# A 64x32 array shape for mask and products, and a new order of stages

### What does this kernel compute?

```python
x = L0_attn_x                                   # (8, 512, 128)
xn = _layernorm(x)
x = x + attention(xn, ...) + windowed_stack(xn, ...)

# windowed_stack: DEPTH 6, HEADS 16, DIM_HEAD 64, WINDOW 32
for i in range(DEPTH):
    # attn_layer
    q, k, v = split(shift_tokens(x) @ Wqkv[i])
    q, k = l2norm(q) * q_scale[i], l2norm(k) * k_scale[i]
    q, k = rotary(q), rotary(k)
    # each window of 32 tokens looks at itself and at the window before it
    sim = einsum('bhwie,bhwje->bhwij', bq, bk2) * 8.0
    sim = where(mask, -max, sim)
    out = einsum('bhwij,bhwje->bhwie', softmax(sim), bv2)
    x = out @ Wo[i] + x
    # ffn_layer
    a, gate = split(layernorm(shift_tokens(x)) * g + b @ W1[i] + b1[i])
    x = a * gelu(gate) @ W2[i] + b2[i] + x
```

### What does the change do?

Mask and products move to the array shape of the scores, 64 rows and 32 columns. The mask becomes eight matmuls with 32 columns each in place of two with 128; each product matmul is split into two halves of the keys, with half as many output columns (65 in place of 130), and the zero padding of the values goes. With it the values are copied by one ScalarE copy of 128 partitions in place of two of 64, and the shifted values `vb` by two transfers in place of four. The stage lists of all engines are reordered and reach up to two units back (two dashes), and the PSUM slots are dealt anew. The next layer's q, k and v weights arrive in eight pieces, one per batch, and the other weights are waited for one by one.

```diff
 PE_ORDER = stages(
-    "q0 k0 qT3- kT3- r2- s3- vb2- k1 va2- kT0 q1 qT0 v0 r3- k2 va3- vb3- s0 q2 wo- qT1 r0 v1 kT1 centre- vb0 va0 "
-    "var- q3 v2 s1 k3 qT2 h0- kT2 h1- r1 h2- s2 vb1 v3 va1 y- ")
+    "r0- v1- qT1- vb0- va0- centre-- kT1- q3- var-- k3- s1- qT2- kT2- v2- s2- r1- h0-- v3- h1-- h2-- vb1- va1- "
+    "qT3- k0 kT3- q0 r2- s3- y-- va2- k1 r3- vb2- q1 qT0 kT0 k2 va3- vb3- v0 q2 s0 wo- ")
 DVE_ORDER = stages(
-    "rotate_q0 rotate_k0 norms0 s3- scale_k0 vb2- scale_q0 va2- rotate_k1 turn2- rotate_q1 va3- vb3- turn3- "
-    "norms1 s0 scale_q1 rotate_q2 residual- scale_k1 rotate_k2 norms2 vb0 va0 scale_k2 scale_q2 z- rotate_q3 s1 "
-    "rotate_k3 turn0 hid0- norms3 hid1- hid2- s2 scale_q3 vb1 va1 scale_k3 turn1 y- ")
+    "rotate_k1- rotate_q1- turn2-- va3-- vb3-- turn3-- norms1- s0- scale_q1- scale_k1- rotate_q2- residual-- "
+    "rotate_k2- norms2- vb0- va0- scale_k2- scale_q2- rotate_q3- z-- s1- rotate_k3- turn0- norms3- s2- scale_k3- "
+    "hid0-- scale_q3- hid1-- hid2-- vb1- va1- turn1- rotate_k0 rotate_q0 s3- norms0 va2- y-- scale_k0 scale_q0 "
+    "vb2- ")
...
 SLOTS_OF = (
-    "q0 r2 vb2 q1 vb3 q2 r0 centre k3 r1 va1",
-    "kT3 s3 kT0 qT0 r3 va3 s0 qT1 kT1 va0 v2 qT2 kT2 s2 y",
-    "k0 va2 v0 wo v1 s1 h1 vb1",
-    "qT3 k1 k2 vb0 q3 h0 h2 v3",)
+    "r0 vb0 kT1 s1 s2 h2 k0 y q1 v0 s0",
+    "va0 k3 h1 qT3 kT3 s3 r3 qT0 k2",
+    "v1 centre kT2 r1 v3 va1 r2 va2 vb2 kT0 va3 q2",
+    "qT1 q3 qT2 v2 h0 vb1 q0 k1 vb3 wo",)
...
                 s = t % VTILES
                 wait(sp, "v_read", unit, t)
-                sp.dma_start(vb[32:64, s, 0, :, :], va[0:32, s, 0, :, :]).then_inc(vb_ready[t], 16)
-                sp.dma_start(vb[64:96, s, 1, :, :], va[32:64, s, 0, :, :]).then_inc(vb_ready[t], 16)
-                sp.dma_start(vb[96:128, s, 1, :, :], va[64:96, s, 1, :, :]).then_inc(vb_ready[t], 16)
+                sp.dma_start(vb[32:128, s, :, :], va[0:96, s, :, :]).then_inc(vb_ready[t], 16)
                 if t:
-                    sp.dma_start(vb[0:32, s, 0, :, :], va[96:128, (t - 1) % VTILES, 1, :, :]).then_inc(vb_ready[t], 16)
+                    sp.dma_start(vb[0:32, s, :, :], va[96:128, (t - 1) % VTILES, :, :]).then_inc(vb_ready[t], 16)
...
-                    nc.scalar.copy(va[0:DH, n % VTILES, 0, :, 0:DH], ps[0:DH])
-                    nc.scalar.copy(va[DH:P, n % VTILES, 1, :, 0:DH], ps[DH:P]).then_inc(S["v_read"], 1)
+                    nc.scalar.copy(va[:, n % VTILES, :, 0:DH], ps).then_inc(S["v_read"], 1)
...
             def scores(t):
-                for r in range(2):
-                    rows = slice(DH * r, DH * r + DH)
-
-                    nc.tensor.matmul(slot("s", t)[:, r, :], pair16[rows, :, :].rearrange("p a n -> p (a n)"),
-                                     mask[rows, 0 if t == 0 else 1, :],
-                                     start=True, stop=False, skip_group_check=True)
+                for g in range(4):
+                    for r in range(2):
+                        rows = slice(DH * r, DH * r + DH)
+
+                        nc.tensor.matmul(slot("s", t)[32 * g:32 * g + 32, r, :], unit16[rows, :],
+                                         mask[rows, 0 if t == 0 else 1, :],
+                                         start=True, stop=False, skip_group_check=True)
...
             def products(kind, t):
                 a = ("va", "vb").index(kind)
-                for r in range(2):
-                    for n, values in enumerate((vb, va)):
+                for n, values in enumerate((vb, va)):
+                    for r in range(2):
+                        at = (2 * n + r) * PITCH
                         for g in range(4):
-
-                            last = nc.tensor.matmul(
-                                slot(kind, t)[32 * g:32 * g + 32, r, 0:4 * PITCH].rearrange("p (w d) -> p w d", d=PITCH)[
-                                    :, n::2, 0:VA],
-                                probT[:, 4 * r + 2 * a + n, 32 * g:32 * g + 32],
-                                values[:, t % VTILES, :, 2 * (4 * a + g) + r, :],
-                                start=True, stop=True, skip_group_check=True)
+                            for b in range(2):
+                                keys = slice(DH * b, DH * b + DH)
+
+                                last = nc.tensor.matmul(
+                                    slot(kind, t)[32 * g:32 * g + 32, b, at:at + VA],
+                                    probT[keys, 4 * r + 2 * a + n, 32 * g:32 * g + 32],
+                                    values[keys, t % VTILES, 2 * (4 * a + g) + r, :],
+                                    start=True, stop=True, skip_group_check=True)
...
+            def next_weights(unit, batch, starts, layer):
...
+                early.load_qkv(sp, io, ahead, (layer + 1) % 2, batch)
...
                 elif kind == "s":
                     wait(pe, "qT_read", unit, n)
                     wait(pe, "kT_read", unit, n)
+                    passed(pe)
                     last = scores(n)
```

More of the change, by code:

```diff
@@ L29 @@
 INNER = HEADS * DH
+PIECE = 3 * INNER // BATCH
 QCH = INNER // P
@@ L53, in __init__ @@
         self.rot = sb("rot", [P, TPB, 4, DH])
-        self.pair16 = sb("pair16", [P, 2, DH], BF16)
+        self.unit16 = sb("unit16", [P, WIN], BF16)
         self.mask = sb("mask", [P, 2, SEQ], BF16)
@@ L64, in __init__ @@
         self.kT = [sb(f"kT{i}", [P, QCH, WIN + P]) for i in range(2)]
[L65 to L83, removed]
+        self.va = sb("va", [P, VTILES, HEADS, VA])
+        self.vb = sb("vb", [P, VTILES, HEADS, VA])
+        self.S = {n: sem("ws_" + n) for n in ("const_loaded", "const_ready", "w_qkv", "qks_loaded", "w_o", "w_1", "w_2",
+                                              "w_small", "cleared", "mask_loaded", "kept", "fetched")}
@@ new lines, in load_o, with load_1, load_2, load_small @@
+    def load_o(self, sp, io, l):
+        sp.dma_start(self.w_o[:, :, :].rearrange("p c n -> p (c n)"), io["w_o"][l]).then_inc(self.S["w_o"], 16)
+    def load_1(self, sp, io, l):
+        sp.dma_start(self.w_1[:, :, :, :].rearrange("p a j n -> p (a j n)"), io["w_1"][l]).then_inc(self.S["w_1"], 16)
+    def load_2(self, sp, io, l):
+        sp.dma_start(self.w_2[:, :, :], io["w_2"][l].rearrange("(j p) n -> p j n", p=JW)).then_inc(self.S["w_2"], 16)
+    def load_small(self, sp, io, l):
+        sp.dma_start(self.b_1[:, :, :].rearrange("p a j -> p (a j)"), io["b_1"][l]).then_inc(self.S["w_small"], 16)
+        sp.dma_start(self.vec[:, :], io["vec"][l]).then_inc(self.S["w_small"], 16)
@@ L85, in kept, with load_qks, load_qkv @@
+    def load_qks(self, sp, io, l, half):
+        sp.dma_start(self.qks[:, half, :, :].rearrange("p a n -> p (a n)"), io["qk_scale"][l]).then_inc(self.S["qks_loaded"], 16)
+    def load_qkv(self, sp, io, l, half, piece):
+        columns = bass.ds(piece * PIECE, PIECE)
+        sp.dma_start(self.w_qkv[:, half, :, :].rearrange("p b n -> p (b n)")[:, columns],
+                     io["w_qkv"][l][:, columns]).then_inc(self.S["w_qkv"], 16)
     def kept(self):
@@ L121, in _ @@
             sp.dma_start(mask32[:, :, :], io["mask"]).then_inc(early.S["mask_loaded"], 16)
-            early.load_qkv(sp, io, 0, 0)
+            for piece in range(BATCH):
+                early.load_qkv(sp, io, 0, 0, piece)
+            early.load_qks(sp, io, 0, 0)
             sp.dma_start(early.rot[:, :, :, :], io["rot"]).then_inc(early.S["const_loaded"], 16)
-            early.load_ff(sp, io, 0)
+            early.load_o(sp, io, 0)
+            early.load_1(sp, io, 0)
+            early.load_2(sp, io, 0)
+            early.load_small(sp, io, 0)
         @block.gpsimd
@@ L134, in _ @@
             for v in (early.va, early.vb):
-                pool.memset(v[:, :, :, :, :], 0.0).then_inc(cleared, 1)
+                pool.memset(v[:, :, :, :], 0.0).then_inc(cleared, 1)
             pool.wait_ge(cleared, 11)
@@ L140, in _ @@
             for v in (early.va, early.vb):
-                pool.memset(v[0:DH, :, 0, :, DH:VA], 1.0).then_inc(ready, 1)
-                pool.memset(v[DH:P, :, 1, :, DH:VA], 1.0).then_inc(ready, 1)
+                pool.memset(v[:, :, :, DH:VA], 1.0).then_inc(ready, 1)
         @block.vector
@@ L179, in _ @@
                 rows = slice(DH * r, DH * r + DH)
-                nc.scalar.copy(early.pair16[rows, :, :], ident[rows, None, rows].broadcast_to([DH, 2, DH])).then_inc(
+                nc.scalar.copy(early.unit16[rows, :], ident[rows, DH * r:DH * r + WIN]).then_inc(
                     early.S["const_ready"], 1)
@@ L588 @@
 PE_ORDER = stages(
-    "q0 k0 qT3- kT3- r2- s3- vb2- k1 va2- kT0 q1 qT0 v0 r3- k2 va3- vb3- s0 q2 wo- qT1 r0 v1 kT1 centre- vb0 va0 "
-    "var- q3 v2 s1 k3 qT2 h0- kT2 h1- r1 h2- s2 vb1 v3 va1 y- ")
+    "r0- v1- qT1- vb0- va0- centre-- kT1- q3- var-- k3- s1- qT2- kT2- v2- s2- r1- h0-- v3- h1-- h2-- vb1- va1- "
+    "qT3- k0 kT3- q0 r2- s3- y-- va2- k1 r3- vb2- q1 qT0 kT0 k2 va3- vb3- v0 q2 s0 wo- ")
 DVE_ORDER = stages(
[3 rows of a table removed]
```

(93 more changed lines are left out.)

### What does the profiler show before the change?

How to read it: one execution, slowest core, us unless ns; L and a number is a source line. 1 busy time by engine, 2 the same in 40 slices (tenths; PEclk the granted TensorE clock), 3 DMA queues, 4 the chain that set the end, 5 groups by cost and what they waited for, 6 DMA issues and landing times. The chain is left out here.

```text
span 3806.1 us, 123350 instructions
## 1 busy us (share of the span) xinstructions
PE 3546.5 (93%) x51360; PEld 2001.1 (53%) x51360; DVE 3233.6 (85%) x3696; ACT 2526.1 (66%) x3409; POOL 1558.0 (41%) x926
## 2 busy tenths in 40 slices
PE   5999879899999999999999999999999999999997
PEld 2333245555555555555555555555555555555554
DVE  7999778788888888888888888888888889888895
ACT  4888757667666666666766667667666666666764
POOL 4333144344434444434444434344444434444341
PEclk7999989999999999999999999999999999999999
DMA  2000011111121111121111111111211111211112
GB/s 69 2 1 1 23 44 34 28 27 34 29 61 34 27 34 28 37 58 27 34 28 34 50 38 34 28 29 38 55 34 29 27 40 27 62 29 27 37 30 62
DMA packets 60833, 130.63 MB, mean 34 GB/s; under 512 B 16004, under 2 KB 31880, under 8 KB 60424
## 3 DMA queue, kind: packets, MB, share of 16 engines
q1 hardware_dynamic: 60424, 124.06, 13.4%
HBM read 23.58 MB, written 4.19 MB: 7 GB/s over the span
## 5 line engine op out<-in xcount | busy, mean ns | idle before, releaser
L798 POOL TENSOR_TENSOR half_sq<-sq 128x1024 f32<-128x1024 f32 x192 | 500.9, 2609 | 1541.9 <-ACT sq L933 1531.9
L1072 PE MATMUL slot<-w_qkv,xs 128*128 (+1 forms) x2304 | 1102.7, 608 | 25.6 <-issue 17.3
L803 POOL TENSOR_TENSOR cosq<-cosq,sinq 128x1024 f32<-128x1024 f32 x384 | 902.2, 2366 | 368.7 <-DVE sinq L843 368.7
L933 ACT ACTIVATE sq<-slot 128x1024 f32<-128x1024 f32 x384 | 392.0, 1021 | 405.3 <-PE slot L1072 405.3
L1072 PEld LDWEIGHTS slot<-w_qkv,xs 128*128 128x128 f32 x2304 | 411.2, 192 | 432.2 <-issue 423.5
L841 DVE TENSOR_TENSOR cosq<-slot,table 128x1024 f32<-128x1024 f32 x384 | 467.7, 1218 | 143.4 <-ACT sq L933 133.1
L869 DVE TENSOR_TENSOR qk<-cosq,ry 128x1024 f32<-128x1024 f32 x384 | 517.8, 1359 | 11.6 <-ACT ry L990 9.5
L843 DVE TENSOR_TENSOR sinq<-slot,table 128x1024 f32<-128x1024 f32 x384 | 465.8, 1213 | 0.0
L1023 PEld LDWEIGHTS slot<-ident,qk 128*128 128x128 f32 x3072 | 349.5, 141 | 215.0 <-issue 125.3
L1023 PE MATMUL slot<-ident,qk 128*128 128x128 f32 x3072 | 396.1, 275 | 36.4 <-DVE qk L869 32.2
L1053 PE MATMUL slot<-vb,probT 128*32 128x130 f32 x6144 | 327.7, 280 | 16.9 <-issue 10.6
(11 more groups left out here) (123 smaller groups left out, 4940.6 us busy)
## 6 DMA issues: line engine op xcount, KB each, us to landing
vb<-va SPq DMA_DIRECT2D x720, 130.0 KB, 2.3
w_qkv<-in_w_qkv SPq DMA_DIRECT2D x21, 512.0 KB, 5.3
w_o<-in_w_o SPq DMA_DIRECT2D x6, 512.0 KB
w<-in_w SPq DMA_DIRECT2D x6, 342.0 KB
res<-in_x SPq DMA_DIRECT2D x4, 512.0 KB, 5.3
out<-w_qkv SPq DMA_DIRECT2D x8, 256.0 KB, 3.2
kept<-res SPq DMA_DIRECT2D x1, 1536.0 KB, 6.2
w<-in_w SPq DMA_DIRECT2D x6, 171.0 KB
```

The costliest lines, as they stand in the source:

```text
L798: nc.gpsimd.tensor_tensor(half_sq[:, :, :], squares[:, :, 0, :], squares[:, :, 1, :], ALU.add).then_inc(S["folded"], 1)
L803: nc.gpsimd.tensor_tensor(cosq[:, side], cosq[:, side], sinq[:, side], ALU.add).then_inc(S["qk"[side] + "_added"], 1)
L933: nc.scalar.activation(sq[:, "qk".index(name)].rearrange("p h d -> p (h d)"), flat(name, n), ACT.Square).then_inc(S[name + "_squared"], 1)
L1072: last = nc.tensor.matmul(slot(kind, n)[:, i, :], xs[:, n * P:(n + 1) * P], w_qkv[:, (0 if layer is None else layer) % 2, "qkv".index(kind ...
```

### What were the times without the change?

| | before |
|---|---|
| median of three runs | 3822.78 us |
| the profiled execution, its span | 3806.1 us |
| PE (TensorE matmuls) busy | 3546.5 us, 93% |
| PEld (TensorE weight loads) busy | 2001.1 us, 53% |
| DVE (VectorE) busy | 3233.6 us, 85% |
| ACT (ScalarE) busy | 2526.1 us, 66% |
| POOL (GpSimd) busy | 1558.0 us, 41% |
| PE matmul records | 51360 |

### Faster or slower?

Faster: a run takes 4.1% less time than it did.

The changed kernel takes 3663.48 us (median; 3657.78 to 3668.27) against 3822.23 us for the kernel before: a ratio of 0.9586, 95% interval 0.9572 to 0.9599, or 159 us less. The profiled execution took 3665.08 us, its span is 3663.1 us.

The account below looks back on a forecast made before the run. TensorE was taken as the bound, then whether VectorE can follow. From 3823 us, 94 us saved on products and 14 us of loss added gave 3743 us, range 3655 to 3830 us.

Parts of the forecast that it names:

- TensorE sets the pace: Windowed stack: TensorE busy 669 of 700 us, VectorE 606, so the distance between TensorE's starts counts, then whether VectorE follows.
- the products of a tile go from 1.91 to 1.42 us: va and vb on TensorE: 128 records at the scores' pace, 0.49 us less a tile, 94 us over 192 tiles.
- the mask costs about the same: Mask ahead of the scores: eight matmuls on eight array parts can overlap, so about the present 0.32 us.
- feared serial run of four mask matmuls: Mask matmuls of one row half run serially: 184 us more, about 3913 us; slower by over 0.2% had chance 0.18.
- the forecast's own 14 us of loss: Allowance over the whole kernel for reordering, longer issue waits, new VectorE waits and drain, against fewer ScalarE copies: 14 us.
- the reordering is nearly nothing: Stage order: TensorE's waits in 1200 us are only 9.2 us for VectorE's qk and 17.4 us for issue before scores.
- a third more instructions can lengthen the waits for issue: TensorE's issue waits ahead of the scores, 17.4 us in 1200, longest 5.1, can grow; counted within 14 us of loss.
- ScalarE loses half of its value copies: ScalarE's value copies halve, an offset to possible new waits; no size of its own, counted within the 14 us.

### Why the prediction had the direction right and half of the size

The forecast was 3743 us, 80 us less than before, within 3655 to 3830 us; measured were 3663 us, 159 us less. The kernel repeats a unit of work 48 times, one for each of 8 batches in 6 layers. The outcome has one main cause that only both parts of the change make together: TensorE's own stages became shorter, and the new order kept TensorE supplied with instructions while it ran 29% more matmul records a unit. With the new shapes alone, in the old order, the kernel took 3928 us, 2.9% more than before; with the new order alone, old shapes, it took 3802 us, 0.4% less; with both, 3663 us, 4.1% less. The weights arrived in the new, smaller pieces in all three; that alone is worth about 10 us, if anything.

| order and slots | shapes | time (us) | with TensorE's loop shifted by 128 instructions |
|---|---|---|---|
| before | before | 3822 | 3795 |
| before | new | 3928 | 4014 |
| new | before | 3802 | not run |
| new | new | 3663 | 3765 |

The kernel before took 3822 us beside the changed kernel and 3814 to 3818 us beside the other runs; the percentages go by the time beside each run.

- That TensorE sets the pace was right. It is busy 677 of 700 us after the change, where VectorE, with 620 us, still follows.
- That the products of a tile go from 1.91 to 1.42 us, 94 us in all, was right in kind and somewhat too large. Read from one tile, as in the forecast, they take 1.56 us, 0.35 us less; counted over all units they save 84 us. The estimate gave them the pace of the scores, 11 ns a record. Of the tile's first product, the 32 records on shifted values took 0.27 us up to the next group, 8 ns each, but the 32 on unshifted values 0.51 us, 16 ns each.
- That the mask costs about the same was wrong by a little: it takes 0.09 us less a tile, 17 us. With the two wide mask matmuls put back alone the kernel took 3690 us, 26 us more. The feared serial run of four mask matmuls did not occur: the first score starts 0.23 us after the first of the eight, which overlap each other and the first scores and are listed with 0.41 us in all. The 3913 us named for that case leaves out the forecast's own 14 us of loss; with it the sum is 3927 us.
- That the reordering is nearly nothing, 14 us of loss with the drain and the added instructions, is the step that failed. In the traces, whose spans differ by 143 us, everything beside the products gains 59 us: waits of TensorE for other engines 28, the mask 18, the scores 18 and idle times called "issue" 4, less 9 in other stages. "Issue" is idle time of TensorE in which the profile shows nothing that it waited for. The order was priced as if the shapes were the old ones, where it is indeed worth little (14 us of gain). With the new shapes it decides between 3928 and 3663 us, 265 us. TensorE idles on "issue" for 4.99 us a unit in the old order and 1.77 us in the new one, which is 155 us over 48 units, and waits for other engines fall from 1.33 to 0.50 us, 40 us. The rest lies in TensorE's own stages: the mean granted clock is 0.985 in place of 0.969, and between the first and the last output projection it was at the lower level for 27 us in place of 150.
- That a third more instructions can lengthen the waits for issue was a right fear, but it was not followed to its price. At the place of the measured kernel it came to nothing (1.86 us a unit before, 1.77 after). With TensorE's loop moved by 128 instructions and nothing else changed, it came to 3.16 us a unit and 101 us. The kernel before gained 20 us by the same move. So a good part of the 159 us hangs on where the instruction blocks begin: at the shifted place the change is worth 30 us. The forecast had no term for this place, so that the time came out within its range owes something to luck.
- That ScalarE loses half of its value copies was named, but given no time. With the old shapes in the new order TensorE waited 0.55 us a unit for the second of two copies, 26 us over 48 units; a copy of 64 partitions took 1.01 us, as long as one of 128.

That the issue stalls are a lack of instructions is borne out by three things: they fall in the middle of a stage that has no semaphore wait, a shift of the loop alone moves them and changes their sum, and of those over 0.5 us most end within a narrow time, 1.24 to 1.56 us, after a packet of instructions has landed. The Trainium skill ("Runtime: NRT & Kernel Launch", section "Instruction fetch mechanics") says that instructions arrive in blocks of 16 KiB, 256 instructions. The trace agrees: 8.21 MB in 501 packets are 16.4 KB each. The same section of the Trainium skill says that the fetch is hidden because the sequencer issues more slowly than the blocks fill. Here the measurement decides otherwise: the kernels tried show issue stalls of 1.1 to 6.5 us a unit, most of them in scores and products, where a matmul record and its weight load together leave every 8 to 16 ns in the changed kernel.

What stays open is which feature of the new order saves the stalls; the lists of all engines and the PSUM slots were always put back together. With two pairs of scores and products pulled apart in the old order, the stalls at the products fell from 32.5 to 9.6 us in 1200 us, but those at the scores stayed at 48 us and the time at 3931 us; a third such place was not pulled apart. The two places of the loop that were tried also don't tell how far a third would go.

### What carries over to other kernels?

When a change splits matmuls into many short ones, price the supply of instructions as well as the stages: look for idle times that begin in the middle of a stage and that the profile puts down to no other engine or transfer, and time a second place of the loop before crediting the gain to the change. A new shape and a new order should not be priced as separate terms when one makes the pace that the other has to feed. Both parts alone may be worth nothing or less.

### What did the runs show of the hardware?

- Moving TensorE's loop by 128 instructions changed the time by +101 us (new order, new shapes), +86 us (old order, new shapes) and -20 us (kernel before).
- TensorE stalled in the middle of a stage and mostly went on 1.24 to 1.56 us after a 16 KB packet of instructions had landed (196 stalls of over 0.5 us, with the new shapes in the old and in the new order).
- Within an idle time of 1.9 us TensorE's granted clock fell from 1.00 to 0.50, and it stayed there for over 3 us, though TensorE worked again.
- Eight bfloat16 matmuls of 512 columns on eight parts of the array took 0.23 us up to the start of the next stage, two of them on two halves 0.32 us.
- A ScalarE copy from PSUM of 64 partitions by 1024 elements took 1.01 us, the same as one of 128 partitions.
